# A fused attention and feed-forward block: three float32r passes replaced by plain float32 products, one ring of 20 weight slots, another order of loads

### What is the reference?

```python
def first_layer(x, ctx):                       # 16 heads of 32
    q, k, v = split(layernorm(x) @ w_qkv + b_qkv)
    x = x + attention(q, k, v, mask) @ w_ao + b_ao
    q = layernorm(x) @ w_q + b_q
    k, v = split(ctx @ w_kv + b_kv)
    x = x + attention(q, k, v, mask) @ w_co + b_co
    return x + gelu(layernorm(x) @ w1 + b1) @ w2 + b2     # 512 -> 2048 -> 512

def second_layer(x, ctx):                      # 32 query heads on 8 key heads of 16
    q, k, v = x @ Wq + bq, ctx @ Wk + bk, ctx @ Wv + bv
    out = grouped_attention(q, k, v, mask) @ Wo + bo
    return layernorm(out + x) * gamma + beta
```

### What does the change do?

All products become plain float32. The staging slots, the rings of high and low parts and their rounding and subtraction on ScalarE and VectorE go, for weights, rows of x and the hidden activations. All 37 weight units go, in the order of their use, through one ring of 20 slots of 512 KB. The loads begin with x, the columns and rows of biases and scales and two units of the self-attention's keys, and the context follows. TensorE turns the context and then the rows of x, makes all keys, queries and the first values of the self-attention, and makes the cross-attention's keys between the score tiles of the self-attention. Lines of the diff that repeat these forms are left out.

```diff
 UNIT = 2 * BANK
-SPLIT_UNITS = ([("k", SELF, 0), ("k", SELF, 1), ("q", SELF, 0), ("q", SELF, 1), ("v", SELF, 0), ("v", SELF, 1),
-                ("w1", MLP, 0)]
-               + [unit for j in range(M // 2 - 1) for unit in (("w1", MLP, j + 1), ("w2", MLP, j))]
-               + [("w2", MLP, M // 2 - 1)])
-PLAIN_UNITS = [("k", CROSS, 0), ("k", CROSS, 1), ("v", CROSS, 0), ("v", CROSS, 1), ("o", SELF, 0), ("o", SELF, 1),
-               ("q", CROSS, 0), ("q", CROSS, 1), ("kv", GROUPED, 0), ("o", CROSS, 0), ("o", CROSS, 1),
-               ("q", GROUPED, 0), ("q", GROUPED, 1), ("o", GROUPED, 0), ("o", GROUPED, 1)]
-UNIT_NAMES = SPLIT_UNITS + PLAIN_UNITS
-SPLIT = {name: n for n, name in enumerate(SPLIT_UNITS)}
-PLAIN = {name: n for n, name in enumerate(PLAIN_UNITS)}
-STAGES = 4
-RING = 6
-SPLIT_BEFORE_MLP = 2 * RING
-FIRST_PLAIN = 4
-PLAIN_RING = 5
+UNIT_NAMES = ([("k", SELF, 0), ("k", SELF, 1), ("q", SELF, 0), ("q", SELF, 1), ("v", SELF, 0), ("v", SELF, 1),
+               ("k", CROSS, 0), ("k", CROSS, 1), ("v", CROSS, 0), ("v", CROSS, 1), ("o", SELF, 0), ("o", SELF, 1),
+               ("q", CROSS, 0), ("q", CROSS, 1), ("kv", GROUPED, 0), ("o", CROSS, 0), ("o", CROSS, 1), ("w1", MLP, 0)]
+              + [unit for j in range(M // 2 - 1) for unit in (("w1", MLP, j + 1), ("w2", MLP, j))]
+              + [("w2", MLP, M // 2 - 1), ("q", GROUPED, 0), ("q", GROUPED, 1), ("o", GROUPED, 0), ("o", GROUPED, 1)])
+UNIT_AT = {name: n for n, name in enumerate(UNIT_NAMES)}
+RING = 20
...
-JOBS = [("ctx", CROSS, 0), ("ctx", CROSS, 1), ("k", CROSS, 0), ("k", CROSS, 1),
-        ("k", CROSS, 2), ("row", SELF, 0), ("row", SELF, 1), ("k", CROSS, 3),
-        ("k", SELF, 0), ("k", SELF, 1), ("k", SELF, 2), ("q", SELF, 0),
-        ("k", SELF, 3), ("q", SELF, 1), ("q", SELF, 2), ("q", SELF, 3),
-        ("v", SELF, 0), ("v", SELF, 1), ("v", CROSS, 0), ("out", SELF, 0),
+JOBS = [("ctx", CROSS, 0), ("ctx", CROSS, 1), ("row", SELF, 0), ("row", SELF, 1),
+        ("k", SELF, 0), ("k", SELF, 1), ("k", SELF, 2), ("k", SELF, 3),
+        ("q", SELF, 0), ("q", SELF, 1), ("q", SELF, 2), ("q", SELF, 3),
+        ("v", SELF, 0), ("v", SELF, 1), ("k", CROSS, 0), ("k", CROSS, 1), ("k", CROSS, 2), ("k", CROSS, 3),
+        ("v", CROSS, 0), ("out", SELF, 0),
...
-        stage = sb("stage", [P, STAGES, UNIT])
-        w_hi, w_lo = sb("w_hi", [P, RING, UNIT], F32R), sb("w_lo", [P, RING, UNIT], F32R)
-        w_plain = sb("w_plain", [P, PLAIN_RING, UNIT])
+        w = sb("w", [P, RING, UNIT])
...
-        xT = [sb("xT_hi", [P, C, TOK], F32R), sb("xT_lo", [P, C, TOK], F32R)]
+        xT = sb("xT", [P, C, TOK])
...
-        ctx_rows = t[:, 0:B, :, :].rearrange("p b i k -> p b (i k)")
-        hT = [sb("hT_hi", [P, H_RING, TOK], F32R), sb("hT_lo", [P, H_RING, TOK], F32R)]
+        ctx_rows = sb("ctx_rows", [P, B, D])
...
-        def load_split(sp, n):
-            wait(sp, unit_low, n - STAGES + 1)
-            sp.dma_start(stage[:, n % STAGES, :],
-                         a["units"][UNIT_NAMES.index(SPLIT_UNITS[n])]).then_inc(unit_loaded[n % STAGES], 16)
-
-        def round_unit(act, n):
-            act.wait_ge(unit_loaded[n % STAGES], 16 * (n // STAGES + 1))
+        def load_unit(sp, n):
             if n >= RING:
-                act.wait_ge(*unit_used(SPLIT_UNITS[n - RING]))
-            nc.scalar.copy(w_hi[:, n % RING, :], stage[:, n % STAGES, :]).then_inc(unit_high, 1)
-
-        def rest_of_unit(dve, n):
-            dve.wait_ge(unit_high, n + 1)
-            nc.vector.tensor_tensor(w_lo[:, n % RING, :], stage[:, n % STAGES, :], w_hi[:, n % RING, :].bitcast(F32),
-                                    ALU.subtract).then_inc(unit_low, 1)
-
-
-        def load_plain(sp, n):
-            if n >= FIRST_PLAIN + PLAIN_RING:
-                sp.wait_ge(*unit_used(PLAIN_UNITS[n - PLAIN_RING]))
-            place, at, _ = plain_place(n)
-            sp.dma_start(place, a["units"][UNIT_NAMES.index(PLAIN_UNITS[n])]).then_inc(plain_loaded[at], 16)
-
-        def plain_place(n):
-
-            if n < FIRST_PLAIN:
-                return w_first[:, n, :], n, 1
-            slot = (n - FIRST_PLAIN) % PLAIN_RING
-            return w_plain[:, slot, :], FIRST_PLAIN + slot, (n - FIRST_PLAIN) // PLAIN_RING + 1
+                sp.wait_ge(*unit_used(UNIT_NAMES[n - RING]))
+            sp.dma_start(w[:, n % RING, :], a["units"][n]).then_inc(unit_loaded[n % RING], 16)
 
         def unit_there(pe, unit):
 
-            if unit in SPLIT:
-                n = SPLIT[unit]
-                pe.wait_ge(unit_low, n + 1)
-                return [w[:, n % RING, :] for w in (w_hi, w_lo)]
-            place, at, loads = plain_place(PLAIN[unit])
-            pe.wait_ge(plain_loaded[at], 16 * loads)
-            return [place]
-
+            n = UNIT_AT[unit]
+            pe.wait_ge(unit_loaded[n % RING], 16 * (n // RING + 1))
+            return w[:, n % RING, :]
...
-            for b in range(B):
-                sp.dma_start(ctx_rows[:, b, :], a["ctx"][b]).then_inc(ctx_loaded[b], 16)
-            load_plain(sp, 0)
             sp.dma_start(X[:, :, :], a["x"].rearrange("b p d -> p b d")).then_inc(x_loaded, 16)
             sp.dma_start(cols[:, :], a["cols"]).then_inc(cols_loaded, 16)
             load_rows(0)
-            load_plain(sp, 1)
-            for n in range(3):
-                load_split(sp, n)
+            for n in range(2):
+                load_unit(sp, n)
+            for b in range(B):
+                sp.dma_start(ctx_rows[:, b, :], a["ctx"][b]).then_inc(ctx_loaded[b], 16)
+            for n in range(2, 4):
+                load_unit(sp, n)
             sp.dma_start(mask[SELF][:, 0, :], a["mask_self"]).then_inc(mask_loaded[SELF], 16)
-            load_split(sp, 3)
+            load_unit(sp, 4)
             load_rows(1)
-            for n in range(4, 6):
-                load_split(sp, n)
-            for n in (4, 5, 2, 3, 6, 7):
-                load_plain(sp, n)
+            for n in range(5, 10):
+                load_unit(sp, n)
             load_rows(2)
             for ph in (CROSS, GROUPED):
                 sp.dma_start(mask[ph][:, :, :], a[f"mask{ph}"].rearrange("b p k -> p b k")).then_inc(
                     mask_loaded[ph], 16)
-            load_plain(sp, 8)
-            for n in range(6, 10):
-                load_split(sp, n)
+            for n in range(10, 17):
+                load_unit(sp, n)
             load_rows(3)
-            for n in (9, 10):
-                load_plain(sp, n)
+            for n in range(17, 24):
+                load_unit(sp, n)
 
             sp.wait_ge(normed, ln_at(SELF, 1) + 1)
             sp.wait_ge(bias_added, ln_at(SELF, 1) + 1)
...
                 at = ROW_AT[kind, GROUPED]
                 sp.dma_start(row(kind, GROUPED), a["rows"][at:at + D].partition_broadcast(P)).then_inc(
                     last_rows_loaded, 16)
-            for n in range(10, 14):
-                load_split(sp, n)
-                if n < 12:
-                    load_plain(sp, n + 1)
-
+            for n in range(24, 32):
+                load_unit(sp, n)
...
-            for n in range(14, len(SPLIT)):
-                load_split(sp, n)
-                if n in (14, 15):
-                    load_plain(sp, n - 1)
+            for n in range(32, len(UNIT_NAMES)):
+                load_unit(sp, n)
...
-            def high_of_rows(ph, b):
-                job = ("row", ph, b)
-                act.wait_ge(made["row"], count(job))
-                if ph == MLP and b == 0:
-                    act.wait_ge(made["v"], count(("v", SELF, B - 1)))
-                nc.scalar.copy(xT[0][:, :, tokens(b)], chunks(bank(job))).then_inc(row_high, 1)
-
             def keep_rows(ph, b):
                 job = ("row", ph, b)
                 act.wait_ge(made["row"], count(job))
-                if ph == GROUPED and b == 0:
+                if ph == CROSS and b == 0:
+                    act.wait_ge(made["v"], count(("v", SELF, B - 1)))
+                elif ph == MLP and b == 0:
                     act.wait_ge(made["q"], count(("q", CROSS, (C - 1, B - 1))))
-                nc.scalar.copy(x_plain[:, :, tokens(b)], chunks(bank(job))).then_inc(kept["row"], 1)
+                elif ph == GROUPED and b == 0:
+                    act.wait_ge(hidden_made, M)
+                nc.scalar.copy(xT[:, :, tokens(b)], chunks(bank(job))).then_inc(kept["row"], 1)
...
+            keep_rows(SELF, 0)
+            keep_rows(SELF, 1)
+            for m in range(C):
+                keep_keys(SELF, m)
             keep_keys(CROSS, 0)
+
+            exponentials(SELF, 0)
             keep_keys(CROSS, 1)
-            round_unit(act, 0)
+            exponentials(SELF, 1)
             keep_keys(CROSS, 2)
-            high_of_rows(SELF, 0)
-            high_of_rows(SELF, 1)
-            round_unit(act, 1)
-            round_unit(act, 2)
+            exponentials(SELF, 2)
             keep_keys(CROSS, 3)
-            keep_keys(SELF, 0)
-            round_unit(act, 3)
```

(135 more changed lines are left out.)

3 lines of the change are left out of this document (removed).

### What did one profiled run look like?

The page is one execution under the profiler, slowest core; times in us unless marked ns, Lnnn a source line. Parts: engine busy times, 40 slices in busy tenths (PEclk is TensorE's granted clock), DMA queues, the critical chain, the costliest instruction groups (busy, mean ns, idle before and its releaser), DMA issues.

```text
span 226.1 us, 3773 instructions; the slowest of 8 cores (219.9 to 226.1 us)
## 1 busy us (share of the span) xinstructions
PE 186.5 (82%) x1240; PEld 140.1 (62%) x1240; DVE 136.5 (60%) x462; ACT 100.8 (45%) x338; POOL 57.7 (25%) x57
## 2 busy tenths in 40 slices
PE   2774999995793899699499489999999899979990
PEld 1553999743652854595274389999998758435530
DVE  0156436499527168839965765566652256997874
ACT  3117260257910114847615165555511119999700
POOL 2030600034423005330691300000000213765711
PEclk9999699998578599979959959999999999999998
DMA  6999498895000005500058427964000000000001
GB/s 154 213 284 341 171 261 257 308 357 186 9 3 0 0 0 127 199 3 0 0 174 241 167 59 228 337 229 173 3 0 0 1 3 0 4 1 0 3 20 75
DMA packets 9319, 25.95 MB, mean 115 GB/s; under 512 B 1108, under 2 KB 2900, under 8 KB 9172
## 3 DMA queue, kind: packets, MB, share of 16 engines
q1 hardware_dynamic: 9300, 25.71, 36.6%
HBM read 25.05 MB, written 0.66 MB: 114 GB/s over the span
## 4 chain that ended last, share of the span: by engine, by line
PE 51%; ACT 15%; DVE 12%; issue 7%; DMA 6%; POOL 5%; SPq 1%; POOLq 0%; DVEq 0%; ACTq 0%
PE ps L860 41%; ACT t L470 12%; DMA stage<-in_units 6%; PE ps L965 4%; DVE t L655 3%; POOL t L404 2%; PE ps L952 2%; DVE z L592 2%; POOL mean_var L388 2%; DVE t L637 2%; PE ps L983 2%; PE ps L845 2%; DVE stats L574 1%; ACT w_hi L252 1%; DVE X L667 1%
## 5 line engine op out<-in xcount | busy, mean ns | idle before, releaser
L470 ACT ACTIVATE t<-t,neg_max 128x128 f32<-128x128 f32 x128 | 49.5, 390 | 23.6 <-DVE neg_max L655 23.5
L404 POOL TENSOR_TENSOR t<-t,recip 128x512 f32<-128x512 f32 x32 | 33.5, 1057 | 53.8 <-DVE recip L607 53.8
L256 DVE TENSOR_TENSOR w_lo<-stage,w_hi 128x1024 fp32r<-128x1024 f32 x22 | 27.1, 1243 | 19.8 <-ACT w_hi L252 19.8
L252 ACT CAST w_hi<-stage 128x1024 fp32r<-128x1024 f32 x22 | 22.7, 1047 | 17.0 <-PE ps L860 14.5
L860 PE MATMUL ps<-xT_hi,w_lo 128*128 128x256 f32 x96 | 29.1, 303 | 1.4 <-DVE xT_lo L596 1.4
L965 PE MATMUL ps<-ident,t 128*128 128x128 f32 x128 | 23.4, 317 | 7.7 <-ACT pT L297 4.2
L860 PE MATMUL ps<-xT_lo,w_hi 128*128 128x256 f32 x96 | 28.6, 297 | 0.0
L860 PE MATMUL ps<-xT_hi,w_hi 128*128 128x256 f32 x96 | 28.5, 297 | 0.0
L965 PEld LDWEIGHTS ps<-ident,t 128*128 128x128 f32 x128 | 15.8, 157 | 19.0 <-POOL t L404 13.6
L397 POOL TENSOR_TENSOR X<-X,rows 128x512 f32<-128x512 f32 x8 | 11.2, 1398 | 63.1 <-PE ps L845 56.3
L470 ACT ACTIVATION_READ_ACCUMULATOR t<-t,neg_max 128x1 f32 x128 | 24.2, 189 | 0.0
(11 more groups left out here) (81 smaller groups left out, 293.2 us busy)
## 6 DMA issues: line engine op xcount, KB each, us to landing
stage<-in_units SPq DMA_DIRECT2D x22, 512.0 KB, 6.4
w_plain<-in_units SPq DMA_DIRECT2D x11, 512.0 KB, 7.3
k_blocks<-in_units SPq DMA_DIRECT2D x4, 512.0 KB, 11.2
rows<-in_rows SPq DMA_DIRECT2D x1, 1088.0 KB, 16.8
rows<-in_rows SPq DMA_DIRECT2D x2, 512.0 KB, 13.0
rows<-in_rows SPq DMA_DIRECT2D x1, 768.0 KB, 17.0
rows<-in_rows SPq DMA_DIRECT2D x3, 256.0 KB, 6.9
t<-in_ctx SPq DMA_DIRECT2D x2, 256.0 KB, 3.5
```

Source lines behind the costliest of these rows:

```text
L252: nc.scalar.copy(w_hi[:, n % RING, :], stage[:, n % STAGES, :]).then_inc(unit_high, 1)
L256: nc.vector.tensor_tensor(w_lo[:, n % RING, :], stage[:, n % STAGES, :], w_hi[:, n % RING, :].bitcast(F32), ALU.subtract).then_inc(unit_lo ...
L404: nc.gpsimd.tensor_tensor(tn, tn, recip[:, at % T_RING, :].unsqueeze(2).to_broadcast([P, QUAD, P]), ALU.mult).then_inc(probs_done, 1)
L470: ins = nc.scalar.activation(tn, tn, ACT.Exp, bias=neg_max[:, at % T_RING, i:i + 1], scale=-1.0, accum_out=sums[:, at % T_RING, i:i + 1])
```

### How fast was the old version?

| | |
|---|---|
| time, median of 2 runs | 228.36 us (227.6 to 229.11) |
| profiled execution, its own time | 227.96 us |
| span of the slowest core, number 6 | 226.1 us (cores: 219.9 to 226.1) |
| TensorE matmul busy | 186.5 us, 82% |
| VectorE / ScalarE / GpSimd busy | 136.5 / 100.8 / 57.7 us |
| mean granted TensorE clock, core 6 | 0.914 |
| chain of waits, by engine | TensorE 51%, ScalarE 15%, VectorE 12%, issue 7%, DMA 6%, GpSimd 5% |
| chain, first lines | products at L860 41%, exponentials at L470 12%, loads into the staging slots 6% |

### What happened to the run time?

The edit cost 5.6% of the run time.

The changed kernel takes 239.76 us (median of 11 runs, 237.88 at the lowest), the kernel before, timed beside it, 227.05 us (median of 10). The ratio of the two is 1.0555, with a 95% interval of 1.0515 to 1.0594: slower by 5.6%, some 12.7 us. In four of the 11 executions some cores ran at a lower granted clock (252.9 to 264.9 us), and the ratio leaves such executions out. The profiled execution took 238.69 us; its slowest core, number 6, spans 236.9 us at a mean granted clock of 0.939.

What follows compares the result with a forecast made beforehand. The prediction took TensorE to bound the kernel where the change acts hardest, the feed-forward part, and summed 228.4 + 11 (feed-forward) + 0 (front) - 1 (low part of x) = 238.4 us; it predicted 238.5 us, range 233 to 243.5.

Steps and rivals of the forecast that it cites:

- the feed-forward products: Feed-forward part: 64 plain products of 256 columns and 32 of 512 cost +9 to +13 us, say +11, all on the path.
- weights and GELU keep ahead: Feed-forward part: weights and GELU stay ahead of TensorE, so the products' whole extra cost is on the path.
- The self-attention's products: Self-attention: 32 column products and 8 row products cost 4 to 5 us more as plain float32.
- The earlier start: Front: x and its weights come first, nothing is rounded or split, so self-attention products start about 6 us earlier.
- the moved keys: Cross-attention's keys, some 7 us of TensorE, fall between self-attention's scores and delay its last score tile; VectorE's pace hides part.
- the front: Ahead of the feed-forward part: earlier start, dearer self-attention products and moved keys together give 0, within 3 us either way.
- the low part of x: Just before the feed-forward part: the low part of x, 0.70 us on the chain, and its neighbours go, -1 us.
- The way to the other side: Whole kernel: earlier start kept whole, full clock between attentions; front gives back 6 us, feed-forward costs 9; about 230 us.

### Why was the prediction right, and which of its steps was off?

**The main cause: the feed-forward products.** The prediction priced a plain float32 product against three float32r passes and summed 64 of 256 columns and 32 of 512 to +11 us (9 to 13), all on the path. The stretch grew from 46.5 to 56.9 us in the median of the cores, +10.4 us, and from 47.46 to 58.1 us on the slowest core. With this swap alone in the old kernel, its rounding, rings and loads untouched, the stretch took 57.3 us and the kernel 1.041 times as long as before. That is the main cause of the slowdown, shown by itself. Per product a plain one takes 0.43 us with 256 columns and 0.86 us with 512. Three passes took 0.35 and 0.70 us, by the starts of the records in the old kernel: 12 passes of 256 columns (four products) began at 159.98 us, six of 512 columns (two products) at 161.40, and what follows at 162.79 us:

```profile
159.98 0.28 PE L860 MATMUL ps<-xT_hi,w_lo 128*128 128x256 f32 x1
...
161.40 0.40 PE L860 MATMUL ps<-w_hi,hT_lo 128*128 128x512 f32 x1
...
162.79 0.28 PE L860 MATMUL ps<-xT_hi,w_lo 128*128 128x256 f32 x1
```

So 64 x 0.08 + 32 x 0.16 is the 10 us. The Trainium skill, "FP8 and Floating Point Precision", section "TensorE Precision Notes", states that true float32 takes four passes through the array. The trace comes near it: 0.86 to 0.70 us is 1.23, where four passes to three would give 1.33 if all took the same time. The measured 1.23 is what the price here goes by.

**Nothing else takes part in that stretch.** The prediction held that weights and GELU keep ahead. In the changed kernel TensorE was busy for 58.10 of 58.10 us, and all its waits from 130 to 190 us come to 1.4 us (waiting line, what it waited for, us in total, times, longest):

```profile
PE ps L966 <- ACT xT L398: 0.7, 1, 0.7
PE ps L759 <- ACT xT L398: 0.7, 1, 0.7
```

These are the waits for the turned rows of x ahead of the first product of the feed-forward part and ahead of the grouped attention's queries. The 39 us of VectorE and 21 us of ScalarE that the change saves are busy time off the path. In the feed-forward part VectorE went from 25.4 to 0.7 us, and the stretch got longer. The low clock at its head is in both kernels (0.50 until about 136 us on the slowest core), so it explains nothing of the difference.

**The self-attention's products.** Predicted 4 to 5 us dearer, where the prediction's own prices give 3.4 to 4.8 us for 32 column and 8 row products. With all split products plain in the old kernel, the time from the first product on x to the last score tiles rose from 27.0 to 30.6 us, 3.6 us. The term was right in kind and a little large. The 17.70 us that the prediction read as the self-attention's projections begin with eight matmul records of the cross-attention's keys; the first product on x on that core starts at 24.37 us, not at 22.34.

**The earlier start.** Predicted about 6 us. The first product on x starts at 16.9 in place of 24.1 us, 7.2 us earlier. Only 2.1 us of this come from the new order: with the old order, plain products and the one ring it starts at 19.0 us. Another 3.6 us lie between that and the old kernel with all products plain (22.6 us), which still rounds, subtracts and stages the weights. The last 1.6 us lie between that run and the kernel before, which are the same program up to this product, so they are spread between runs.

**The step that was off: the moved keys.** The prediction let the cross-attention's keys, about 7 us, be hidden in part, because VectorE sets the pace between the score tiles. For the front to come to 0, with 6 us of earlier start against 4 to 5 us of dearer products, 5 to 6 us of the keys had to be hidden. It was some 1.3 us. The keys take 7.3 us of TensorE. With the old order, plain products and the one ring, TensorE goes from the first product on the values to the last score tiles in 16.08 us on every core, and in the changed kernel in 22.03 us, 5.95 us more. From 16.8 to 54.5 us TensorE has no gap in the changed kernel, and VectorE waits for it. Timeline of VectorE of the changed kernel:

```profile
51.45 0.16 DVE L528 RECIPROCAL recip<-sums 128x4 f32<-128x4 f32 x1
55.68 0.69 DVE L558 TENSOR_TENSOR t<-ps,mask_self 128x512 f32<-128x512 f32 x1 [4.06 <-PE ps L836]
```

It sits idle for 4.06 us until the last score tiles come. The earlier start gave 2.1 us and was lost again at once. The self-attention's 32 column products took 13.8 us in the old order and 15.8 us in the changed kernel (medians). Core 1 of the changed kernel did them in the time of the old order:

```profile
16.26 14.08 PE L759 MATMUL ps<-xT,w 128*128 128x256 f32 x64 [0.68 <-ACT xT L398]
```

The slowest core took 15.76 us for the same 64 matmul records: 8 of them ran from 16.8 to 20.0 us, and 19 in the next 4 us. Four other cores were slow at their head in the same way. The new order of loads had left TensorE idle for its first 12.36 us; in the old one it worked from 4.2 us on, with short waits, and made the keys there. The views give a granted clock of 1.00 for both stretches, but the clock records of the trace begin only at 20.3 us on the slowest core and at 15.4 us on core 1. That the head ran at the lower clock after the long idle time is therefore likely and not shown.

Together the new order costs some 5 us: 5.95 for the keys and 2.0 for the slow head, less 2.1 for the earlier start, come to 5.9 us at the last score tiles, where the medians differ by 5.8 us (54.6 against 48.9). With the old order put back the feed-forward part starts at 124.7 us against 129.8, and the kernel took 232.6 and 233.2 us where all cores kept their clock, against 238 to 240 for the changed kernel, at another time. Two medians of one program can differ by up to 2.6 us (the kernel before starts its feed-forward part at 127.9 us, and the one with only the feed-forward products plain, the same program up to there, at 125.3), so the 5 us at the feed-forward part are less exact than the lengths that agree on all eight cores. An attempt to keep the new order and only move the last score tiles forward ended the first output projection later still, at 75.1 us in place of 70.0, though partly at a lower clock.

**Ahead of the feed-forward part.** The prediction had 0 for the front, within 3 us, and -1 us for the low part of x. The feed-forward part starts 1.9 us later in the median of the cores (129.8 against 127.9), and at the same moment on the two slowest. Read at that start, the terms are +2.7 for all products plain in the old kernel (127.9 to 130.6 us), -5.8 for the rounding, subtraction and staging gone, with the old order kept (130.6 to 124.7 us), and +5.1 for the new order (to 129.8 us). To the end of the first output projection the changed kernel is 2.9 us behind (70.0 against 67.1), at the edge of the stated 3. It stayed so near 0 because large terms cancelled: rounding and staging gone gave back 5.8 of the 7.8 us that the plain products and the new order cost. That is in part luck. The prediction's -1 us for the removal was for the low part of x just ahead of the feed-forward stretch, and its size is about right: from the end of the first output projection to the feed-forward part the changed kernel takes 59.8 us, the old one 60.8. No run shows the removal by itself.

**The sum.** Predicted 238.4 us: 228.4 + 11 + 0 - 1. Measured 239.76 us, with 227.05 us before. The time was 1.4 us above the forecast, the difference 2.7 us above it (12.7 against 10), for the base of 228.4 us, from two runs, was 1.3 us too high. By the medians of the spans the change is +10.4 us from the feed-forward part, +1.9 ahead of it, and the same 48 us behind it both times (span less the end of the feed-forward part). The way to the other side, 230 us, wanted the earlier start kept whole, the full clock between the attentions and 9 us for the feed-forward part. The start was given back, and the clock hardly rose: 0.88 from 70 to 128 us on the slowest core, against 0.85 before.

### What carries over to other kernels?

Price a change of number format by the distance between starts in the stage where TensorE has no gap; what it frees on other engines counts only where they end a wait. Before moving products out of a start-up wait so that something else can begin earlier, ask whether the place they go to has a gap on that engine: here the earlier start gave 2.1 us, and 6 of the 7.3 us of moved products came back as time. Check too at what rate the products run that now come first after a long idle time: here they lost the 2.1 us again. When several parts change at once, swap one part in the old kernel with all the rest left running; that tells a price from a wait.

### What did the runs show of the hardware that was not expected?

TensorE's granted clock can settle at 0.81 for more than half of a run on some cores and not on others. With the old order put back in the changed kernel, one profiled execution showed this on core 0 (us, then busy us and number of records of PE, PEld, DVE, ACT and POOL, then clock, DMA share, GB/s):

```profile
0.00:100.00 100.00, 81.18 (x495) 57.92 (x497) 47.48 (x175) 32.76 (x120) 22.91 (x28) 0.93 0.74 220
100.00:150.00 50.00, 43.90 (x184) 29.16 (x181) 14.85 (x50) 14.45 (x47) 11.57 (x9) 0.79 0.20 66
150.00:246.50 96.50, 89.14 (x432) 53.19 (x430) 35.22 (x182) 33.56 (x149) 21.03 (x20) 0.81 0.02 7
```

Spans and mean clocks of the first four cores of that execution:

```profile
core 0: 246.5 us, clock 0.852
core 1: 249.1 us, clock 0.840
core 2: 229.8 us, clock 0.952
core 3: 230.0 us, clock 0.937
```

The Trainium skill, "TensorE: Matmul & The Clock Gate", section "Seeing it yourself", states that a peak-current limiter takes a whole die to 13/16 of the clock. The level agrees with the 0.81 measured here. The extent does not: cores 0 and 1 were slowed, while cores 2 and 3 of the same die kept a mean clock of 0.952 and 0.937, and the measurement decides.
